# One new order of calls for all engines of a graph-network kernel, and key rows by transposes

**Trace summary.** How to read it: one execution, slowest core, us unless ns; L and a number is a source line. 1 busy time by engine, 2 the same in 40 slices (tenths; PEclk the granted TensorE clock), 3 DMA queues, 4 the chain that set the end, 5 groups by cost and what they waited for, 6 DMA issues and landing times.

```text
span 401.3 us, 5392 instructions; the slowest of 8 cores (390.5 to 401.3 us)
## 1 busy us (share of the span) xinstructions
PE 347.3 (87%) x1776; PEld 271.7 (68%) x1776; DVE 263.2 (66%) x722; ACT 219.5 (55%) x420; POOL 210.0 (52%) x192
## 2 busy tenths in 40 slices
PE   7978899789969893999998899889988989899980
PEld 6333445465646773889796798778877877789880
DVE  0677764946358645487579648945893789379386
ACT  1498965554922792068507850894179327915700
POOL 1027724554085335048067657764876397733972
PEclk9999988878877885788899999999999999999995
DMA  6769910241014100000002000100100000000011
GB/s 189 256 172 284 188 50 17 54 107 52 0 29 130 52 2 1 0 0 2 0 2 52 2 0 21 34 1 2 29 25 1 2 1 2 0 1 2 0 54 52
DMA packets 10571, 18.72 MB, mean 47 GB/s; under 512 B 1840, under 2 KB 3760, under 8 KB 10544
## 3 DMA queue, kind: packets, MB, share of 16 engines
q1 hardware_dynamic: 10544, 18.38, 17.5%
HBM read 17.33 MB, written 1.05 MB: 46 GB/s over the span
## 4 chain that ended last, share of the span: by engine, by line
PE 24%; DVE 22%; POOL 17%; issue 15%; ACT 10%; POOLq 0%; DVEq 0%; ACTq 0%
PE ps_c L1462 5%; POOL g_lo L514 4%; POOL x_state L528 3%; POOL x_state L525 3%; PE ps_a L1431 3%; POOL w_lo L510 3%; DVE h_lo L885 3%; ACT wt_a L1174 3%; PE ps_a L1538 2%; DVE elu_t L875 2%; PE ps_d L1441 2%; POOL rstd_q L519 2%; PE ps_c L1512 2%; DVE stats_q L838 2%; ACT wt_bc L1145 2%
## 5 line engine op out<-in xcount | busy, mean ns | idle before, releaser
L514 POOL TENSOR_TENSOR g_lo<-elu_t,g_hi 128x512 fp32r<-128x512 f32 x48 | 61.8, 1311 | 29.8 <-ACT elu_t L1204 29.4
L519 POOL TENSOR_TENSOR rstd_q<-var_q,half 128x2 f32<-128x2 f32 (+1 forms) x27 | 19.3, 715 | 68.2 <-DVE var_q L845 68.1
L1563 PE MATMUL ps_d<-w_hi,g_hi 128*128 128x256 f32 x192 | 48.6, 290 | 5.3 <-ACT g_hi L1204 5.3
L1563 PE MATMUL ps_d<-w_lo,g_hi 128*128 128x256 f32 x192 | 47.3, 283 | 0.0
L1195 ACT CAST h_hi<-elu_t 128x256 fp32r<-128x256 f32 x24 | 9.7, 407 | 65.1 <-DVE elu_t L875 64.6
L1563 PEld LDWEIGHTS ps_d<-w_hi,g_hi 128*128 128x128 f32 x192 | 36.9, 192 | 6.4 <-ACT g_hi L1204 6.1
L510 POOL TENSOR_TENSOR w_lo<-w_stage,w_hi 128x512 fp32r<-128x512 f32 x16 | 20.1, 1280 | 33.1 <-ACT w_hi L1168 33.1
L1563 PEld LDWEIGHTS ps_d<-w_lo,g_hi 128*128 128x128 f32 x192 | 36.9, 192 | 0.3
L1538 PE MATMUL ps_a<-h_hi,w_hi 128*128 128x256 f32 (+1 forms) x96 | 33.7, 360 | 0.7 <-ACT elu_t L1204 0.7
L894 DVE TENSOR_TENSOR ps_d<-ps_d,x_state 128x512 f32<-128x512 f32 x12 | 8.3, 694 | 39.3 <-POOL x_state L528 33.5
L1545 PE MATMUL ps_a<-h_lo,w_hi 128*128 128x256 f32 (+1 forms) x96 | 27.4, 353 | 6.2 <-DVE h_lo L885 6.2
(11 more groups left out here) (171 smaller groups left out, 914.2 us busy)
## 6 DMA issues: line engine op xcount, KB each, us to landing
w_stage<-in_ff_w SPq DMA_DIRECT2D x16, 256.0 KB, 5.8
w_stage<-in_adjT SPq DMA_DIRECT2D x8, 256.0 KB, 7.1
adj_in<-in_adj SPq DMA_DIRECT2D x8, 256.0 KB, 4.8
adj_in<-in_ff_w SPq DMA_DIRECT2D x8, 256.0 KB, 3.2
xT<-in_xT SPq DMA_DIRECT2D x2, 512.0 KB, 5.1
wg<-in_gat_w SPq DMA_DIRECT2D x2, 512.0 KB, 6.7
x<-in_x SPq DMA_DIRECT2D x2, 512.0 KB, 8.1
out<-x SPq DMA_DIRECT2D x4, 256.0 KB, 2.6
```

Source lines behind the costliest of these rows:

```text
L514: nc.gpsimd.tensor_tensor(g_lo[:, c, :], whole[:, c % 2, :], g_hi[:, c, :].bitcast(F32), ALU.subtract).then_inc(q_glo, 1)
L519: nc.gpsimd.tensor_tensor(rstd[:, which, cols], var[:, which, cols], half[:, cols], ALU.pow)\
L1563: nc.tensor.matmul(ps_y[:, i // 2, (i % 2) * D:(i % 2 + 1) * D], g_hi[:, c, i * P:(i + 1) * P], w2(w, layer(q), c), start=(c == 0 and w is ...
```

**Old kernel.**

| what | value |
| --- | --- |
| time, median of 3 runs | 396.18 us (395.14 to 400.34) |
| profiled execution, its slowest core (core 1) | 401.3 us |
| profiled execution, core 6 | 393.4 us, mean granted TensorE clock 0.962 |
| TensorE matmul busy, core 1 | 347.3 us (87% of the span) |
| VectorE busy, core 1 | 263.2 us (66%) |
| ScalarE busy, core 1 | 219.5 us (55%) |
| GpSimd busy, core 1 | 210.0 us (52%) |
| core 6, 0 to 160 us: TensorE, VectorE busy | 126.97 and 94.59 us |
| core 6, 160 to 380 us: TensorE, VectorE busy | 202.37 and 157.20 us |

**Task.**

```python
# gat_layer, with mask = (adj > 0) | eye
xl = (x @ W).reshape(B, N, H, F)
e = leaky_relu(asrc[:, :, None, :] + adst[:, None, :, :], 0.2)
attn = softmax(where(mask[..., None], e, -1e9), axis=1)
out = einsum('bsdh,bshf->bdhf', attn, xl)      # elu between the two layers

x = layernorm(x + gat(x))
for l in range(3):                             # N = 512, D = 256, hidden 1024
    scores = si[:, :, None] + sj[:, None, :] + attn_b[l]   # si = x @ w[:d], sj = x @ w[d:]
    attn = softmax(where(mask, leaky_relu(scores, 0.2), -inf), axis=-1)
    h = layernorm(x + attn @ x, g1[l], beta1[l])
    ff = gelu(h @ W1[l] + b1[l]) @ W2[l] + b2[l]
    x = layernorm(h + ff, g2[l], beta2[l])
```

**Change tried.** Every call is cut into its smallest pieces (one block, one chunk, one half), each with the waits that it needs, and the calls of all five instruction streams, the DMA queue's among them, are put in one new order. On TensorE the products of the second feed-forward matrix are no longer taken block by block but mixed over blocks and chunks, with the transposes and attention products of the next step between them. Rows of key terms are made by transposing the broadcast column instead of a matrix product of it with the identity in fp32. The waits that were tied to a place in the order are now written in every call that needs them. The pick below leaves out the lists for VectorE, ScalarE, the DMA queue and the first part.

```diff
@@ TensorE: rows of key terms
                 for i in range(NB):
-                    mm = nc.tensor.matmul(row_of(k)[:, i * P:(i + 1) * P], xl2[:, i, D + 1:D + 2].to_broadcast([P, P]),
-                                          ident[:], start=True, stop=True)
+                    mm = nc.tensor.transpose(row_of(k)[:, i * P:(i + 1) * P], xl2[:, i, D + 1:D + 2].to_broadcast([P, P]),
+                                             ident[:])
...
                 for i in range(NB):
-                    mm = nc.tensor.matmul(ps_turn[:, 0, i * P:(i + 1) * P], col[:, graph(q), 1, i:i + 1].to_broadcast([P, P]),
-                                          ident[:], start=True, stop=True)
+                    mm = nc.tensor.transpose(ps_turn[:, 0, i * P:(i + 1) * P], col[:, graph(q), 1, i:i + 1].to_broadcast([P, P]),
+                                             ident[:])
@@ TensorE: calls cut into single blocks
-            def turn_weights(q, tiles):
-                for i in range(NB):
-                    if tiles[0] == 0:
-                        pe.wait_ge(q_exp, NB * q + i + 1)
-                    for j in tiles:
-                        if q + i + j == 0:
-                            pe.wait_ge(s_top, NB * (UNIT_OF_HEAD[-1] + 1))
-                        if j >= 2 and i == 0:
-                            pe.wait_ge(q_wtT, NB * q + j - 1)
-                        mm = nc.tensor.transpose(ps_turn[:, (j + 1) % 2, i * P:(i + 1) * P], wt[:, i, j * P:(j + 1) * P],
-                                                 ident[:])
-                        if i == NB - 1:
-                            mm.then_inc(q_turn, 1)
...
+            def turn_block(q, i, j):
+                pe.wait_ge(q_exp, NB * q + i + 1)
+                if q + i + j == 0:
+                    pe.wait_ge(s_top, NB * (UNIT_OF_HEAD[-1] + 1))
+                if j >= 2:
+                    pe.wait_ge(q_wtT, NB * q + j - 1)
+                elif q and j == 0:
+                    pe.wait_ge(q_gelu, 2 * (FB * (q - 1) + 6))
+                mm = nc.tensor.transpose(ps_turn[:, (j + 1) % 2, i * P:(i + 1) * P], wt[:, i, j * P:(j + 1) * P],
+                                         ident[:])
+                if i == NB - 1:
...
                         pe.wait_ge(q_n2, NB * (q - 1) + i + 2)
                     else:
                         pe.wait_ge(q_r3, i + 2)
-                for c in chunks:
-                    if i == 0:
-                        pe.wait_ge(q_gelu, 2 * (FB * q + c) + 1)
-                    for w in (w_hi, w_lo):
-                        nc.tensor.matmul(ps_y[:, i // 2, (i % 2) * D:(i % 2 + 1) * D], g_hi[:, c, i * P:(i + 1) * P],
-                                         w2(w, layer(q), c), start=(c == 0 and w is w_hi), stop=False)
-
-            def lo_products(q, i):
-                for c in range(FB):
-                    if i == 0:
-                        pe.wait_ge(q_glo, FB * q + c + 1)
-                    mm = nc.tensor.matmul(ps_y[:, i // 2, (i % 2) * D:(i % 2 + 1) * D], g_lo[:, c, i * P:(i + 1) * P],
-                                          w2(w_hi, layer(q), c), start=False, stop=(c == FB - 1))
-                if i % 2:
+                pe.wait_ge(q_gelu, 2 * (FB * q + c) + 1)
+                if graph(q) == 0:
+                    pe.wait_ge(s_wlo, LAYER_PIECES * layer(q) + LAYER_PIECES // 2 + c // 2 + 1)
+                for w in (w_hi, w_lo):
+                    nc.tensor.matmul(y_block(i), g_hi[:, c, i * P:(i + 1) * P],
+                                     w2(w, layer(q), c), start=(c == 0 and w is w_hi and i % 2 == 0), stop=False, skip_group_check=True)
+
+            def lo_product(q, i, c):
+                pe.wait_ge(q_glo, FB * q + c + 1)
+                mm = nc.tensor.matmul(y_block(i), g_lo[:, c, i * P:(i + 1) * P],
+                                      w2(w_hi, layer(q), c), start=False, stop=(c == FB - 1), skip_group_check=True)
+                if i % 2 and c == FB - 1:
                     mm.then_inc(q_y, 1)
@@ GpSimd: the order of calls
+            split_lo(6)
             gat_inverse_deviation(0)
             elu_low(7)
+            split_lo(7)
             add_bias(1)
-            split_lo(range(8, EARLY))
-
-
-            inverse_deviation(0, first_half, q_var1, 1, q_rstd1)
-            inverse_deviation(0, second_half, q_var1, 2, q_rstd1)
-            pool.wait_ge(q_b1r, 1)
...
+                split_lo(w)
+            attention_deviation(0, 0)
+            split_lo(11)
+            split_lo(12)
+            attention_deviation(0, 1)
+            h_scaled(0, 0)
+            split_lo(13)
+            gelu_lo(0, 0)
+            gelu_lo(0, 1)
...
+            for q in range(1, STEPS - 1):
+                forward_deviation(q - 1, 1)
+                for c in range(7):
                     gelu_lo(q, c)
-                    if q == 0 and c == 1:
-                        gat_inverse_deviation(1)
-                if q and layer(q - 1) < L - 1:
-                    next_x(q - 1, 1)
-                if not more:
-                    inverse_deviation(2, all_nodes, q_var3, 2, q_rstd3)
-                residual_h(q, 0)
-                inverse_deviation(1, first_half, q_var2, 2 * q + 1, q_rstd2)
-                if more:
-                    inverse_deviation(0, first_half, q_var1, 2 * q + 3, q_rstd1)
-                residual_h(q, 1)
-                if more:
-                    inverse_deviation(0, second_half, q_var1, 2 * q + 4, q_rstd1)
-                split_lo(late_pieces(q))
-                if layer(q) < L - 1:
-                    next_x(q, 0)
-            inverse_deviation(2, first_half, q_var3, 2 * B - 1, q_rstd3)
-            inverse_deviation(1, second_half, q_var2, 2 * STEPS, q_rstd2)
-            inverse_deviation(2, second_half, q_var3, 2 * B, q_rstd3)
+                next_scaled(q - 1, 1)
+                next_shifted(q - 1, 1)
+                gelu_lo(q, 7)
+                h_scaled(q, 0)
+                h_shifted(q, 0)
+                h_scaled(q, 1)
+                if q <= 3:
+                    late_lo(q, 0)
+                forward_deviation(q, 0)
+                h_shifted(q, 1)
+                if q <= 3:
+                    next_scaled(q, 0)
+                attention_deviation(q + 1, 0)
+                if q <= 3:
+                    next_shifted(q, 0)
+                    late_lo(q, 1)
+                attention_deviation(q + 1, 1)
@@ TensorE: the order of calls in the steps
-            for q in range(STEPS):
-                more = q + 1 < STEPS
-                for f in range(2):
-                    for c in range(2):
-                        first_product(q, c, (f,))
-                for c in range(2, FB):
-                    first_product(q, c, row=more and c == (ROW_AT if q else FB - 1))
-                hi_products(q, 0)
-                hi_products(q, 2, range(0, FB // 4))
-                lo_products(q, 0)
-                hi_products(q, 1)
-                if more:
-                    turn_weights(q + 1, range(0, 2))
-                lo_products(q, 1)
-                if more:
-                    turn_weights(q + 1, range(2, NB))
-                hi_products(q, 2, range(FB // 4, FB))
-                if more:
-                    attend(q + 1)
-                lo_products(q, 2)
-                if more:
-                    turn_n(q + 1, 0)
-                hi_products(q, 3)
-                lo_products(q, 3)
-                if more:
-                    turn_n(q + 1, 1)
...
+            for q in range(1, STEPS - 1):
+                half_hi(q, 1, 1, 1)
+                first_hi(q, 2, 1)
+                half_lo(q, 1, 1)
+                hi_product(q, 0, 0)
+                first_lo(q, 2)
...
+                first_lo(q, 7)
+                key_row(q + 1)
+                hi_product(q, 1, 0)
+                lo_product(q, 0, 4)
+                lo_product(q, 0, 1)
+                hi_product(q, 0, 3)
+                hi_product(q, 0, 4)
+                hi_product(q, 2, 0)
+                hi_product(q, 1, 3)
...
+                lo_product(q, 0, 6)
+                turn_block(q + 1, 0, 0)
+                lo_product(q, 2, 5)
+                turn_block(q + 1, 0, 1)
+                lo_product(q, 0, 2)
+                hi_product(q, 1, 5)
+                lo_product(q, 2, 4)
+                lo_product(q, 1, 6)
+                hi_product(q, 3, 1)
+                lo_product(q, 3, 3)
+                turn_block(q + 1, 1, 1)
+                turn_block(q + 1, 2, 1)
+                lo_product(q, 1, 2)
...
+                attend(q + 1, 3, 3)
+                hi_product(q, 2, 7)
+                hi_product(q, 2, 3)
+                lo_product(q, 2, 7)
+                hi_product(q, 2, 2)
+                hi_product(q, 3, 3)
+                lo_product(q, 2, 6)
+                turn_n(q + 1, 0)
+                lo_product(q, 2, 1)
+                hi_product(q, 3, 2)
+                lo_product(q, 3, 4)
+                hi_product(q, 3, 6)
```

(254 more changed lines are left out.)

1992 lines of the change are left out of this document (1340 added, 652 removed).

**Estimate beforehand.** TensorE was taken to bound the second part, and call order to decide the first. Gains of 9, 5, 4 and 3 us sum to 21, less 4 for collisions; it predicted 379 us, 8 times in 10 between 368 and 391.

**After the run.** Run time went down by 15.5%.

The changed kernel takes 335.99 us (median of 4 runs, 335.77 to 336.43) against 398.26 us before on the same chip (395.14 to 403.93): a ratio of 0.845, with a 95% interval of 0.838 to 0.852. The profiled execution spans 334.4 us on its slowest core, 332.1 to 334.4 us over the eight, with a mean granted clock of 0.986 to 0.992, where before the cores lay at 0.897 to 0.966.

What follows compares the result with a forecast made beforehand.

Steps and rivals of the forecast that it cites:

- terms for waits: TensorE's waits: 9 us in the steps' gaps; in the first part 5 us at step 0's norm, 4 us at weight scaling.
- collisions on VectorE: Deduction of 4 us from the summed gains, as VectorE is 18.5 of 20 us busy where the next attention ends.
- The first norm: Step 0: TensorE waits 6.9 us for n behind GpSimd's six low weight parts; moving the deviation earlier gains 5 us.
- the scaled weights: First part: transposes wait 10.6 us for GpSimd's scaling; moving elu and weight pieces around it gains 4 us.
- The gaps in the steps: TensorE, 160 to 380 us: half products and second-matrix products fill waits for low h and first GELU chunk, 9 of 17.6 us.
- Key rows: Rows of 4 instead of 8 matmuls, about 0.5 instead of 1.16 us; some 4 us of TensorE time, 3 counted.
- strongest rival: Steps: mixed order delays VectorE's chain to h 2 us in each of five; time near 393 or 398 us; no separate chance.

**Why the prediction was wrong.**

The direction and most of the places were right, the size was not: 379 us, with a range down to 368, against 335.99. The main cause of the gain is the order of the calls, and its largest piece that was run by itself is GpSimd's queue in the first part. With the change's small calls and cheap rows but all streams in the order of before, core 1 at a clock of 0.961 took 387.9 us, against 332.1 us with the new order. With nine pieces of weights moved back in that old order, on GpSimd alone, core 1 of another chip, at 0.980, took 369.0 us: 18.9 of 56 us. The steps of the prediction that failed are the sizes of its terms for waits, taken from TensorE's idle time alone, 9 us in the first part where 32.2 were measured and 9 us in the six steps where 17.4 were, and its 4 us for collisions on VectorE, which had the wrong sign.

**The first norm and the scaled weights, counted at 5 and 4 us.** These terms named the right calls: pieces of weights ahead of a deviation and of the scaling. They were sized by TensorE's waits, 6.9 and 10.6 us, and only in part. Moving those pieces made the first part 18.1 us shorter on a core with a nearly full clock (148.84 to 130.73 us). The page before showed it, on core 1:

```profile
L510 POOL TENSOR_TENSOR w_lo<-w_stage,w_hi 128x512 fp32r<-128x512 f32 x16 | 20.1, 1280 | 33.1 <-ACT w_hi L1168 33.1
```

GpSimd had 33.1 us of idle time before its low parts of weights, waiting for ScalarE's high parts. An in-order queue that waits for something nobody needs yet is delay for all behind it. The whole new first part gave 32.2 us on core 6; what makes up the 14 us beyond the nine pieces was not run.

**The gaps in the steps, counted at 9 of 17.6 us.** With the steps in the order of before and the first part new, the kernel took 353.4 us, so the order of the steps gave 17.4 us. The term counted part of TensorE's idle time and nothing else. In one step idle time fell by 3.0 us and busy time by 1.2 us, for the same 219 matmuls at the same clock. A matmul of 256 columns lasts 0.28 us but follows the one before at 0.12 us, so the first one behind a wait counts in full, and behind the waits for the low half of `h` it lasted 0.39 us. With five waits in the step in the old order and one in the new, that makes some 1.1 us, an estimate from these figures.

The Trainium skill's page "Perfetto Trace Analysis", in "Identifying the Most-Contended Engine", calls matmul busy time a poor measure of how near TensorE is to its limit, because pipelined matmuls look smaller in a trace, and points to the busy time of weight loads, beside the share of peak arithmetic. The trace agrees that matmul busy time is no fixed measure of the work: in that step it fell by 1.2 us, while the weight loads took 30.63 and 30.30 us, almost the same.

**How the steps' gaps were to be filled.** The prediction had TensorE fill them with its own mixed products. With only TensorE's steps new, the kernel took 359.9 us, 6.5 us more than with all engines' steps old. With ScalarE's as well it was 352.9 us. The gain needs the other engines: TensorE's later key row holds up ScalarE's last GELU, and GpSimd behind it, and the last 16.9 us came only with VectorE's, GpSimd's and the DMA queue's orders.

**The clock, not in the sum at all.** Core 6 had 0.94 in the first 160 us, and 0.89 from 80 to 160 us, where the change has 1.00. Windows of 6 us around the transpose of `n` (length; busy time and instructions of TensorE's matmuls and weight loads, VectorE, ScalarE, GpSimd; clock, DMA share, GB/s), before and after the change:

```profile
145.00:151.00 6.00, 0.00 (x0) 0.00 (x0) 1.04 (x3) 0.34 (x1) 4.92 (x5) 0.77 0.01 1
151.00:157.00 6.00, 5.02 (x20) 4.34 (x21) 5.40 (x15) 2.21 (x6) 0.69 (x1) 0.50 0.00 0
```
```profile
112.80:118.80 6.00, 5.98 (x36) 4.91 (x35) 5.03 (x17) 4.61 (x11) 2.92 (x3) 1.00 0.37 95
118.80:124.80 6.00, 6.00 (x34) 5.31 (x33) 5.06 (x16) 2.42 (x6) 3.46 (x4) 1.00 0.11 38
```

Before, TensorE did nothing for 6 us, and the 6 us behind that ran at 0.50, the level of 1.2 GHz: four transposes of `n` took 1.11 us against 0.60 after the change. With the change there is no such gap, and the clock is 1.00, that of 2.4 GHz. TensorE's busy time fell by 22.7 us on core 6; the cheaper rows are 3 to 4 us of that. The clock and the first matmuls behind waits are what the traces show for the rest; how much each is worth was not measured alone.

The Trainium skill's page "TensorE: Matmul & The Clock Gate", in "HAM oscillation — how this bites in real kernels", says that waits between bursts of matmuls throw the gate back, so that the work behind each wait starts at the low level. By that rule the trace agrees, with 0.50 behind the empty window.

**Key rows, counted at 3 us.** The row fell from 1.16 to 0.60 us, where about 0.5 was forecast, but with the product put back the changed kernel took only 1.8 us more.

**Less 4 us for collisions on VectorE.** The prediction took off 4 us because VectorE is busy for 18.5 of 20 us where the next attention ends. Part of that busy time was itself a collision, which the new order removed. The calls for the low half of `h`, the same 24 before and after, on core 6 (busy, mean in ns; idle before):

```profile
L885 DVE TENSOR_TENSOR h_lo<-elu_t,h_hi 128x256 fp32r<-128x256 f32 x24 | 18.5, 791 | 0.8
```
```profile
L1021 DVE TENSOR_TENSOR h_lo<-elu_t,h_hi 128x256 fp32r<-128x256 f32 x24 | 9.4, 435 | 0.0
```

Before, in steps 1 to 4, GpSimd ran its calls for low parts of weights and for the next state beside them, and two such calls of VectorE took 1.84 to 2.00 us; in the first and the last step GpSimd was idle beside them, and two took 0.75 to 0.88 us. TensorE's eight waits for the low half of `h`, 6.2 us, stood behind the slow ones. VectorE's busy time fell by 20.0 us in all, and these calls are 9.1 us of it. New orders of TensorE and ScalarE alone did not change this: with both new in the steps the 24 calls still took 18.7 us.

The prediction's strongest rival had the mixed order hold back products and so VectorE's chain to `h`. With TensorE's order alone new in the steps the kernel did get slower, by 6.5 us, but by another way, the later key row.

**What to carry to other kernels.**

Read the idle time of every in-order queue, not only that of the engine that bounds: a call that waits for something not yet needed delays all calls behind it, and the price shows up two engines away. Move such calls behind the ones that others wait for, and put the engines in one common order, because a better order of one engine can be worse with the old orders of the rest. When gaps are to be closed, count their idle time, the first matmul behind each and the clock that follows them. When VectorE is near its limit, compare the mean time of a call with and without GpSimd at work beside it: a call that takes twice as long beside GpSimd's gains by being ordered away from them.

**What the runs showed of the hardware.**

Two subtractions of 128x256 fp32 tiles on VectorE (the low half of `h`) took 0.75 to 0.88 us with GpSimd idle beside them and 1.84 to 2.02 us with GpSimd's calls on two 128x512 fp32 tiles beside them, where a single one took up to 1.5 us. GpSimd's calls lasted up to 1.46 us there in place of 1.28 us.

TensorE's granted clock was 0.50 in the 6 us behind a wait of 6.9 us, and four fp32 transposes then took 1.11 us in place of 0.60 us at 1.00.

Two calls of 1.3 us on GpSimd, put ahead of the first low half of the GELU, cost the kernel 13.5 us. On core 6 of the profiled executions it was 10.0 us, 1.1 us a step and the rest at the two ends. GpSimd, idle for a third of a step, had no room for them at that place.
